# A new order of the attention slot on TensorE, ScalarE and VectorE in a small language-model tower

**Profiler page.** How to read it: one execution, slowest core, us unless ns; L and a number is a source line. 1 busy time by engine, 2 the same in 40 slices (tenths; PEclk the granted TensorE clock), 3 DMA queues, 4 the chain that set the end, 5 groups by cost and what they waited for, 6 DMA issues and landing times.

```text
span 1027.3 us, 17910 instructions
## 1 busy us (share of the span) xinstructions
PE 924.0 (90%) x5800; PEld 535.5 (52%) x5800; DVE 799.8 (78%) x1116; ACT 695.0 (68%) x1534; POOL 159.9 (16%) x203
## 2 busy tenths in 40 slices
PE   5779999999899999983999999999979999499998
PEld 4445555555555555551444444444424444288887
DVE  3656777777677777774677769999979999978885
ACT  2368888888788888880333338888869999624332
POOL 4322222222222221000000003333310000000000
PEclk9999999999899999996999999999989999699999
DMA  7000000000000000001576687888845656747762
GB/s 237 6 6 27 27 27 27 26 27 27 26 26 26 26 27 22 21 22 41 179 248 236 226 281 260 288 281 287 278 149 196 200 196 210 266 164 240 241 219 78
DMA packets 62132, 138.60 MB, mean 135 GB/s; under 512 B 22208, under 2 KB 33792, under 8 KB 61952
## 3 DMA queue, kind: packets, MB, share of 16 engines
q1 hardware_dynamic: 59600, 135.64, 38.3%
q0 software_dynamic: 2048, 2.10, 1.1%
q10 hardware_dynamic: 432, 0.22, 0.1%
HBM read 65.59 MB, written 68.16 MB: 130 GB/s over the span
## 4 chain that ended last, share of the span: by engine, by line
PE 31%; DMA 6%; ACT 6%; issue 4%; DVE 3%; POOL 2%; SPq 1%; DVEq 0%; ACTq 0%; POOLq 0%
PE ps_c L1536 18%; PE ps_c L1182 12%; DMA work<-gate_scratch 6%; POOL work L1276 2%; ACT work L1238 2%; ACT work L1235 2%; ACT wgate_hl L1241 1%; DVE big L1314 1%; SPq L1095 1%; ACT big L1208 0%; DVE xq_hl L1383 0%; ACT work L1214 0%; DMA work<-work 0%; ACT wgate_hl L1219 0%; DVE wgate_hl L1356 0%
## 5 line engine op out<-in xcount | busy, mean ns | idle before, releaser
L1536 PE MATMUL ps_c<-xq_hl,wup_hl 128*128 (+1 forms) x1152 | 255.7, 382 | 8.8 <-DVE amax L1309 4.4
L705 ACT ACTIVATE lg<-lg,row_max 128x128 f32<-128x128 f32 x512 | 198.3, 395 | 1.7 <-issue 1.7
L1536 PEld LDWEIGHTS ps_c<-xq_hl,wup_hl 128*128 128x128 f16 x1152 | 111.8, 98 | 151.8 <-DVE amax L1309 10.3
L1182 PE MATMUL ps_c<-wdown_hl,work 128*128 128x256 f16 x1152 | 128.3, 275 | 7.5 <-DVE work L1390 7.5
L1536 PE MATMUL ps_c<-xq_hl,wgate_hl 128*128 (+1 forms) x576 | 126.8, 384 | 7.0 <-DVE xq_hl L1294 7.0
L1182 PEld LDWEIGHTS ps_c<-wdown_hl,work 128*128 128x128 f16 x1152 | 113.8, 99 | 22.0 <-issue 7.8
L1204 ACT COPY big<-ps_c 128x1536 f32<-128x1536 f32 x32 | 46.0, 1438 | 100.1 <-PE ps_c L1536 100.1
L836 DVE TENSOR_TENSOR lg<-ps_scores,pos_bias 128x1024 f32<-128x1024 f32 x64 | 78.4, 1225 | 42.5 <-PE ps_scores L574 39.6
L717 ACT COPY pT<-ps_probs 128x1024 f32<-128x1024 f32 x64 | 64.8, 1012 | 59.5 <-PE ps_probs L592 59.5
L592 PE MATMUL ps_probs<-ident,lg 128*128 128x128 f32 x512 | 71.6, 284 | 34.9 <-ACT lg L705 34.9
L1248 ACT CAST work<-xq_hl 128x1536 f16<-128x1536 int16 x32 | 47.1, 1472 | 82.7 <-DVE xq_hl L1383 82.7
(11 more groups left out here) (180 smaller groups left out, 1384.2 us busy)
## 6 DMA issues: line engine op xcount, KB each, us to landing
gate_scratch<-big SPq DMA_DIRECT2D x32, 768.0 KB, 3.4
work<-gate_scratch SPq DMA_DIRECT2D x32, 768.0 KB, 4.3
level_scratch<-work SPq DMA_DIRECT2D x32, 384.0 KB, 2.4
work<-level_scratch SPq DMA_DIRECT2D x32, 384.0 KB, 3.4
qu_scratch<-work SPq DMA_DIRECT2D x32, 384.0 KB, 2.5
xq_hl<-qu_scratch SPq DMA_DIRECT2D x16, 768.0 KB, 5.6
h_scratch<-big SPq DMA_DIRECT2D x16, 512.0 KB, 2.6
xq_hl<-h_scratch SPq DMA_DIRECT2D x16, 512.0 KB, 6.3
```

What stands on the lines that cost most here:

```text
L705: last = act.activation(lg[:, b, q, :], lg[:, b, q, :], ACT.Exp, bias=row_max[:, b, q:q + 1], accum_out=sums[:, b, q:q + 1])
L1182: last = pe.matmul(ps_c[b % 2][:, s // 2, s % 2 * DM:(s % 2 + 1) * DM], o_hl[:, b % 2, xh, k * GT + s * P:k * GT + (s + 1) * P], t["wdown" ...
L1536: last = pe.matmul(ps[:, f, :], w[:, wh, k, cols], xq[:, xh, k, tok], start=i == 0, stop=i == len(terms) - 1)
```

**Timings so far.**

| what | value |
|---|---|
| time, median of 3 (lowest to highest) | 1030.02 us (1027.47 to 1032.55) |
| the profiled execution: its own time, its span | 1029.48 us, 1027.3 us |
| busy in the span: PE / DVE / ACT / POOL | 924.0 / 799.8 / 695.0 / 159.9 us |
| scores (L574), probabilities turned (L592): PE busy over the whole span | 73.9 us, 71.6 us |
| exponentials (L705): ACT busy over the whole span | 198.3 us, and 99.1 us to read their sums |

**Computes.**

```python
h = emb_weight[hash(ids)] @ proj_weight.T * scale          # 64 -> 256
x = layernorm(h)
q, k = split(x @ W_qk); v = x @ W_v                        # 8 heads, 64 / 32 wide
attn = softmax(q @ k.T * SCALE + bias)                     # 128 x 128 per head
h = h + (attn @ v) @ W_out + b_out
h = h + ffn(layernorm(h))                                  # quantised feed-forward
```

**Patch.** On TensorE the slot's order becomes: scores, a first front unit (values, or the quadratic product), the projected embeddings, the product with v, the out-projection, a second front unit (raw or normalised embeddings turned, or keys), the probabilities turned, and last the reciprocals turned. The out-projection and the bias addition move one sequence further back (n-3 in place of n-2). On ScalarE the front copies follow the exponentials, ahead of the copy of the probabilities; the copy of the turned reciprocals stands last. On VectorE the multiplication by the reciprocals opens the slot, and the bias addition, statistics and their aggregation close it. The quadratic product and its reading are moved to slot 1 of a group, the turn of raw embeddings to slot 0; units RAW and NORMAL change places, and the quadratic product takes PSUM bank 1.

```diff
             def quadratic(G, q4):
                 pe.wait_ge(front_read, before(G - 2, RAW) + 1)
+                wait(pe, z_times_e, G)
...
                 if s == 0 and is_seq(g * GS):
-                    return [None, lambda: values(g, par), None]
+                    return [lambda: values(g, par), (lambda: turn_raw(g + 2, par)) if raw else None]
                 if s == 1 and nxt:
-                    return [lambda: turn_normal(g + 1), (lambda: turn_raw(g + 2, par)) if raw else None, None]
+                    return [(lambda: quadratic(g + 2, (q4 + 2) % 4)) if raw else None, lambda: turn_normal(g + 1)]
                 if s == 2 and nxt:
-                    return [(lambda: quadratic(g + 2, (q4 + 2) % 4)) if raw else None, lambda: keys(g + 1, 1 - par, K0), None]
+                    return [lambda: keys(g + 1, 1 - par, K0), None]
...
# TensorE, after the scores
+                if front[0]:
+                    front[0]()
+                if is_seq(n - 3):
+                    wait(pe, h2_done, n - 3)
...
+                    pe.matmul(ps_y[:, 0:DM], eT[...], a["pt"][:, :], start=True, stop=False)
                 if is_seq(n - 2):
                     pe.wait_ge(p_copied, n - 1)
                     wait(pe, o_normed, n - 2)
-                    pe.wait_ge(widened, n - 1)
                     mix(...).then_inc(mixed, 1)
-                if front[0]:
-                    front[0]()
+                if is_seq(n - 3):
+                    pe.wait_ge(o_normed, n - 2)
+                    for k in range(DT): pe.matmul(ps_y[:, 0:DM], oT[...], a["wo"][:, k, :], ...)
+                if front[1]:
+                    front[1]()
                 if is_seq(n - 1):
...
                     last.then_inc(p_turned, 1)
-                if front[1]:
-                    front[1]()
                 if is_seq(n - 2):
-                    (projected embeddings and out-projection of sequence n - 2)
+                    pe.wait_ge(widened, n - 1)
+                    for k in range(DT): pe.transpose(ps_o[...], inv_wide[...], t["ident32"][:, :])
+                    last.then_inc(inv_turned, 1)
...
# ScalarE, after the exponentials
-                if is_seq(n - 2):
-                    act.wait_ge(mixed, n - 1)
-                    wait(act, o_normed, n - 2)
-                    act.copy(inv_T[:, :], ps_o[:, DT * P:2 * DT * P]).then_inc(inv_copied, 1)
-                if front and front[0]:
-                    front[0]()
+                for unit_read in front:
+                    unit_read()
                 if is_seq(n - 1):
                     act.copy(pT[...], ps_p[:, :, :]).then_inc(p_copied, 1)
-                for unit_read in front[1:]:
-                    unit_read()
+                if is_seq(n - 2):
+                    act.wait_ge(inv_turned, n - 1)
+                    wait(act, o_normed, n - 2)
+                    act.copy(inv_T[:, :], ps_o[:, DT * P:2 * DT * P]).then_inc(inv_copied, 1)
```

More of the change, by code:

```diff
@@ L426, in attention @@
         widened = sem("widened")
+        inv_turned = sem("inv_turned")
         inv_copied = sem("inv_copied")
+        stats_wait = sem("stats_wait")
         o_normed = sem("o_normed")
@@ L449, in attention @@
         block = ctx.enter_context(nc.Block())
-        V0, V1, NORMAL, RAW, K0, K1, K2, K3 = units = list(range(8))
+        V0, V1, RAW, NORMAL, K0, K1, K2, K3 = units = list(range(8))
         UNITS = len(units)
@@ L459, in units_of @@
             if g == -1:
-                return [NORMAL, RAW, K0, K1, K2, K3]
+                return [RAW, NORMAL, K0, K1, K2, K3]
             if g == NG - 2:
@@ L514, in quadratic @@
                 pe.wait_ge(front_read, before(G - 2, RAW) + 1)
+                wait(pe, z_times_e, G)
                 for s in range(GS):
-                    last = pe.matmul(ps_f[:, 0, s * ED:(s + 1) * ED], eT[:, q4, s * P:(s + 1) * P], a["c"][:, :],
+                    last = pe.matmul(ps_f[:, 1, s * ED:(s + 1) * ED], eT[:, q4, s * P:(s + 1) * P], a["c"][:, :],
                                      start=True, stop=True)
@@ L522, in turn_normal @@
                 pe.wait_ge(x_normed, G + 1)
+                if is_seq((G + 1) * GS):
+                    pe.wait_ge(z_times_e, G + 2)
                 unit_ready(G - 1, NORMAL)
@@ L531, in keys @@
                 wait(pe, front_read, before(G - 1, k))
-                if k == K0 and is_seq((G + 1) * GS):
-                    pe.wait_ge(z_times_e, G + 2)
                 for u in range(2):
@@ L553, in front_units @@
                 if s == 0 and is_seq(g * GS):
-                    return [None, lambda: values(g, par), None]
+                    return [lambda: values(g, par), (lambda: turn_raw(g + 2, par)) if raw else None]
                 if s == 1 and nxt:
-                    return [lambda: turn_normal(g + 1), (lambda: turn_raw(g + 2, par)) if raw else None, None]
+                    return [(lambda: quadratic(g + 2, (q4 + 2) % 4)) if raw else None, lambda: turn_normal(g + 1)]
                 if s == 2 and nxt:
-                    return [(lambda: quadratic(g + 2, (q4 + 2) % 4)) if raw else None, lambda: keys(g + 1, 1 - par, K0), None]
+                    return [lambda: keys(g + 1, 1 - par, K0), None]
                 if s == 3 and nxt:
-                    return [None, lambda: keys(g + 1, 1 - par, K2), None]
-                return [None] * 3
+                    return [lambda: keys(g + 1, 1 - par, K2), None]
+                return [None] * 2
             def slot(g, s, q4):
@@ L576, in slot @@
                     last.then_inc(scores, 1)
+                if front[0]:
+                    front[0]()
+                if is_seq(n - 3):
+                    wait(pe, h2_done, n - 3)
+                    e_cols = slice((s - 3) % GS * P, ((s - 3) % GS + 1) * P)
+                    pe.matmul(ps_y[:, 0:DM], eT[:, q4 if s > 2 else (q4 + 3) % 4, e_cols], a["pt"][:, :],
+                              start=True, stop=False)
                 if is_seq(n - 2):
@@ L582, in slot @@
                     wait(pe, o_normed, n - 2)
-                    pe.wait_ge(widened, n - 1)
                     mix(s % 2, par if s > 1 else 1 - par, (s - 2) % GS).then_inc(mixed, 1)
-                if front[0]:
-                    front[0]()
+                if is_seq(n - 3):
+                    pe.wait_ge(o_normed, n - 2)
+                    for k in range(DT):
+                        last = pe.matmul(ps_y[:, 0:DM], oT[:, (s + 1) % 2, k * P:(k + 1) * P], a["wo"][:, k, :],
+                                         start=False, stop=k == DT - 1)
+                    last.then_inc(projected, 1)
+                if front[1]:
+                    front[1]()
                 if is_seq(n - 1):
@@ L593, in slot @@
                     last.then_inc(p_turned, 1)
-                if front[1]:
-                    front[1]()
                 if is_seq(n - 2):
[L597 to L601, removed]
-                    for k in range(DT):
[L603 to L607, removed]
+                    pe.wait_ge(widened, n - 1)
+                    for k in range(DT):
+                        last = pe.transpose(ps_o[:, (DT + k) * P:(DT + k + 1) * P],
+                                            inv_wide[:, s % 2, k * P:(k + 1) * P], t["ident32"][:, :])
+                    last.then_inc(inv_turned, 1)
             def mix(b, vpar, vs):
@@ L612, in mix @@
                     for c in range(HP):
-                        pe.matmul(ps_o[c * DV:(c + 1) * DV, k * P:(k + 1) * P], v[:, vpar, vs, HP * k + c, :],
+                        last = pe.matmul(ps_o[c * DV:(c + 1) * DV, k * P:(k + 1) * P], v[:, vpar, vs, HP * k + c, :],
                                          pT[:, b, c % 2 * HP + 2 * k + c // 2, :], start=True, stop=True)
-                for k in range(DT):
-                    last = pe.transpose(ps_o[:, (DT + k) * P:(DT + k + 1) * P],
-                                        inv_wide[:, b, k * P:(k + 1) * P], t["ident32"][:, :])
                 return last
@@ L641, in front0 @@
                 quadratic(0, 0)
+                turn_raw(1, 1)
+                quadratic(1, 1)
                 turn_weights(1)
@@ L644, in front0 @@
                 turn_normal(0)
-                turn_raw(1, 1)
-                quadratic(1, 1)
                 keys(0, 0, K0)
@@ L687, in front_units @@
                 if s == 0 and is_seq(g * GS):
-                    return [None, lambda: copy_values(g, par, V0), lambda: copy_values(g, par, V1)]
+                    return [lambda: copy_values(g, par, V0), lambda: copy_values(g, par, V1)] + (
+                        [lambda: copy_raw(g + 2, (q4 + 2) % 4)] if raw else [])
                 if s == 1 and nxt:
-                    return [lambda: copy_normal(g + 1, 1 - par)] + ([lambda: copy_raw(g + 2, (q4 + 2) % 4)] if raw else [])
+                    return [lambda: copy_normal(g + 1, 1 - par)]
                 if s == 2 and nxt:
```

(53 more changed lines are left out.)

**After the run.** Run time went down by 3.3%.

The changed kernel takes 995.85 us (median; 994.36 to 996.67) against 1029.73 us (1027.47 to 1032.55) for the kernel before: a ratio of 0.9668, 95% interval 0.964 to 0.9696.

The account below looks back on a forecast made before the run. Most attention slots were taken as a loop through ACT and PE, 6.39 us falling to 5.7 us. Half of PE's 34 us wait before the turns, 17 us, gave 1013 us, 8 in 10 between 999 and 1028.

Parts of the forecast that it names:

- this round: Attention slot: exponentials, PE's turn, ACT's copies, next exponentials; 6.39 us a turn, 5.7 us with front copies under the turn.
- the last term: Attention stage: PE's wait before the turns, 34 us over 64 slots, about the most to win; half taken, 17 us.
- already bound by PE: Slots with the quadratic product: said to be set by PE already, counted against the change; no size given.
- The wait of the raw turn: First slot of a group: turn of raw embeddings waits for a copy following the exponentials, perhaps 0.8 us a group.
- may cut that a little: PE's own work per slot, 5.65 us: fewer changes of tile shape may cut it a little; no size given.
- The strongest counter-case: Out-product waits on DVE's late normalisation: half a microsecond per slot, 32 us, ending near 1045 us; slower overall 0.14.

**Why the prediction was wrong.**

**The main cause.** A slot is the work on one sequence, and four slots make a group. In the kernel before, a slot of 6.39 us was a round through two engines: exponentials on ScalarE, turn of the probabilities on TensorE, their copy and then the front unit's copies on ScalarE, and the next exponentials. The change moved the front unit's copies under TensorE's turn, and the round fell to 5.54 us. With that move made alone on the kernel before, with more changes of tile shape than before, the kernel took 1011.0 us against 1028.8 us, 18 of the 34 us won. With nothing but the copies of one front unit put back in the changed kernel, in one slot of four, 15 us came back. The prediction named this round and sized the new one at 5.7 us; that step held. Counted by regular groups, the move alone gave 0.97 us of the 2.16 us won; putting the quadratic product (the one behind the variance of the layer norm) back into its old slot of the changed kernel took 0.77 us away again. These two were measured on different kernels and need not add up; what is left, some 0.4 us, was not taken apart.

**The step that failed** was the last term: "the wait before the turns comes to 34 us, this is about the most there is to win, I take half of it, 17 us". The measured gain is 34 us. Two things were wrong in it. The wait of TensorE was no upper bound. Ahead of the turn of the probabilities it fell from 27.7 to 10.1 us over the same stretch of the trace, and new waits of 12.1 us rose ahead of the turn of raw embeddings (8.3 us put down to ScalarE's copy, 3.8 us to nothing that the profile shows), yet the feed-forward came to begin 35.4 us earlier, because TensorE's own work per slot shrank too and moved between slots. And halving stood in for a sum by slot: 5.7 us in three slots of a group and 6.5 us in the first are 23.6 us against 25.3 us before, 26 us over 15 groups and about 1004 us, by the prediction's own sizes; with the slot that receives the quadratic product left at its 5.96 us it is about 1008 us.

**The slot with the quadratic product** was put down as a loss, "already bound by PE". It was bound by TensorE, at 6.60 us and with no wait ahead of the turn, because it held keys and the quadratic product together. So by the bound there was nothing to win in it. But the change takes the quadratic product out of it, into the slot before, and it fell to 5.54 us, the largest gain of any slot: 1.06 us a group, 14 us over the 13 regular groups. The other three slots together won 1.10 us a group, 14 us as well, not far from the 17 us forecast; so the half that the forecast missed is about what this slot gave. With the product put back there (and the keys behind the out-projection) the slot took 6.31 us and the kernel 1009.96 us, 14 us more.

**The wait of the raw turn** for a copy that follows the exponentials came as sized: 0.8 us was forecast, 0.81 us stands in the trace. But its slot grew by only 0.09 us, from 6.39 to 6.48 us, as the rest of its round had become shorter.

**The changes of tile shape**, "may cut that a little", were given no size in the sum. TensorE's own products in a slot with keys went from 5.65 us to about 5.1 us (5.54 less 0.42 us, which is the 1.39 us from out-projection to turn less the 0.97 us that it takes unhindered); two changes fewer, at about 0.1 us each, are 0.2 us of that, and the rest was not taken apart. Alone it was worth nothing: the order by shape by itself, in two slots of four, left the kernel at 1029.01 us, and TensorE stood still for what it had saved. With two more changes of shape in every slot of the changed kernel only the one slot in which TensorE had no wait grew, by 0.21 us or a little more; the kernel took 1001.86 us. About 3 us lie in that slot; most of the rest lies at the head of the stage and where the loop over groups goes back, at a lower granted clock (0.50 and 0.81). What the shorter work gave together with the shorter round, 5.77 us a slot with the copies alone against 5.54 us, was not run by itself.

**The strongest counter-case**, a late product that waits for VectorE's normalisation in every slot, did not come: TensorE waited 0.2 us in all for it between 60 and 400 us. (On VectorE the multiplication by the reciprocals moved one sequence back; the bias addition kept its sequence, n-3, and moved from the start of the slot to its end.)

The busy time of TensorE misled in the other direction. It was 90% of the span before and after, and it fell by almost exactly the gain, which looks as if less work there had paid. Two runs tell the difference: with the copies moved alone the kernel took 18 us less while TensorE's busy time rose from 924.0 to 926.3 us, and with the order by shape alone its busy time fell to 911.0 us while the kernel took as long as before. The Trainium skill's page "Perfetto Trace Analysis", section Identifying the Most-Contended Engine, says that the busy share of matmuls is a poor measure of how close TensorE is to its roofline, the most it could do; the trace agrees: 90% busy, and two changes of shape more could be hidden in three slots of four.

**What to carry to other kernels.**

- Where two engines hand one buffer back and forth, write down the round, link by link, and look for work of either engine that could be done while the other has the buffer. Here that was worth more than making the busier engine's work shorter: an engine in such a round gave back at its next wait what it had saved.
- Sum the forecast by slot, with what binds each slot, and not by one wait's total: a slot that is bound by work is helped by moving work to a slot that has time, and the waits' total does not show it.

**What the runs showed of the hardware.**

A change of tile shape on TensorE cost about 0.1 us here: with two more in every slot of the changed kernel, the one slot in which TensorE had no wait took 5.83 us in place of 5.62 us. The scores were followed by the next product after 1.06 us where the shape changed (kernel before) and after 0.96 us where it did not (changed kernel). The Trainium skill's page "TensorEngine Tiling (Array Packing)", section Key Properties, says that a change of tiling mode drains the engine; these distances fit that, though they do not show the drain itself.

The hardware loop over the groups runs two turns. The slot in which it is entered took 6.39 us in the kernel before, no more than others; the slot in which it goes back for the second turn took 11.1 us there and 8.33 us in the changed one, 9.40, 9.58 and 9.78 us in three of the experiments on the changed kernel, and 7.02 and 5.82 us in the two on the kernel before. This step of some microseconds differs between kernels by as much as a forecast's smaller terms. In the kernel before and in the changed one ScalarE stood still there for 1.73 us ahead of the exponentials, for nothing that the profile shows, and TensorE waited 2.58 and 2.66 us. The granted clock was then low in the kernel before (0.58 from 260 to 266 us), where the turn of the probabilities took 1.97 us in place of 1.09 us, and 1.00 in the changed one, where it took 1.04 us. Why the clock fell in one and not in the other is not shown.
